# Attention and experts on eight cores: two-bank maxima, maxima rows in the exponentials' ring, a third built pair, roots on GpSimd, late weight splits

## The chip, the cores and the metric

One Trainium2 chip, 8 cores, each with its own 512 of the 4096 tokens; nothing passes between the cores. The time is device microseconds of the slowest core. In the texts PE is TensorE, DVE VectorE, ACT ScalarE, POOL GpSimd; SP is SyncE, which issues all DMAs.

## The reference

```python
# x: (4, 1024, 128); H = 16 heads of 8
x = x + attention(layernorm(x))      # its own layernorm inside, then q, k, v; softmax over all 1024 keys
u = layernorm(x)
xn = u * rsqrt(mean(u * u) + eps) * g
h_s = sum over 2 shared experts of gelu(xn @ W1 + b1) @ W2 + b2          # hidden 512
scores = sigmoid(u @ centroids)                                          # 8 routed experts
gpk, i_topk = top_k(scores, 2); gk = gpk / scores.sum(-1)
x = x + u + h_s + sum over the top 2 of gk * expert(u)
```

## The kernel before

Each core reads its batch's 1024 tokens and computes keys and values for all of them, queries for its own 512. A number in float32 is split into three bfloat16 parts, and a head's scores are one bfloat16 matmul with a stack of 48 rows (six products of parts, 8 rows each). Two heads make a pair; a pair's stacks stand on partitions 8 to 55 and 72 to 119 of `qs` and `ks`. The first `BUILT` = 2 pairs are put together on TensorE with picking matrices (`build`, three matmuls each for q and for two halves of k) and copied by ScalarE (`keep_build`); the other six come by DMA: the parts are stored to DRAM (`q_scr`, `k_scr`, line 376), and SP issues four DMAs a pair (line 390). Behind them SP issues 20 DMAs of 256 KB for the experts' weights (lines 393 and 394).

Attention works in 16 units: a group of 256 queries (two tiles of 128) with one pair of heads, 4 steps each. In a step PE does: `scores` (line 1066), two matmuls of 512 keys, for a unit ahead by `LEAD` = 7 steps; `shifted` (line 1080), four matmuls that fill two banks with scores of 128 keys by 256 queries, less their maximum; `weigh` (line 1102), the exponentials times the values, of an earlier unit. VectorE takes the maximum of each bank of scores (`half_max`, line 745, one bank of 512 each, three banks in turn) and closes a unit with `whole_max` (line 749). GpSimd splits the maxima into three bfloat16 parts (`split_max`, lines 474 to 477). PE turns them into rows (`rows_of_max`, line 1116) in the bank `misc`, and ScalarE copies two sets of three rows into `qs` (`set_bias`, line 573), by which `shifted` subtracts them. ScalarE takes the exponentials (line 606). Finished outputs of two units (a quad) are copied to `o_sb` (line 578), turned on PE (`turn_o`, line 1128) and divided on VectorE (`normalise`, lines 765 and 768).

When the first group of queries is through, its norms (`norms2`, 18 parts, lines 781 to 830) go between the maxima on VectorE, one part behind each: residual, statistics, an inverse root by integer start and three rounds (lines 805 to 818), and the normalised rows `r_tok`. PE turns these (`turn_rows`, line 1137), ScalarE copies them (`take_rows`, lines 585 and 587), VectorE makes the low part (`split_rows`, line 839), and PE routes them (`route_rows`, line 1143); the gates are worked on VectorE (`work_gates`, lines 868 to 894) and go to DRAM and back.

GpSimd also splits each weight matrix into a high and a low part (`split_w`, lines 457 to 465, five operations for each of 10 experts, 50 in all): from unit 4 on four of them behind each `split_max`, the last two after unit 15.

The experts are 17 passes (`FFN`): experts 0 to 6 on the first group, 0 and 1 on the second, 7 to 9 on both, 2 to 6 on the second. A pass is 12 matmuls up (`up`, lines 1157 to 1165) and 12 down (`down`, lines 1224 to 1227); PE goes up(n+1), down(n). ScalarE does Gelu (line 627) and the high part (line 630); in passes on one group GpSimd does the high part of chunk 1 (line 503); VectorE does the low part (`low`, line 924) and gathers the pass before last (`gather`, lines 941 and 948), and GpSimd adds it up (`acc`, line 497). The norms of the second group lie on VectorE between the low parts of passes 1 to 3, and `turn_rows(1)` stands on PE behind down(3).

The order on each engine is written out by hand, with semaphores between the engines:

```python
            for u in range(2, UNITS):
                split_max(u)
                if u >= W_FROM:
                    for n in range(W_EACH * (u - W_FROM), W_EACH * (u - W_FROM + 1)):
                        split_w(n)
```

## Time and profile before

| what | us |
|---|---|
| runs, median of 3 (lowest to highest) | 190.11 (189.64 to 190.30) |
| the profiled execution's own time | 190.64 |
| its span on the slowest core (others from 186.3) | 189.1 |
| busy PE, DVE, ACT, POOL | 173.5, 156.8, 143.8, 87.0 |

A span runs from the first to the last instruction of a core. Matmuls are pipelined, so a PE that is shown busy is not always at its peak. In a timeline "x8" merges eight instructions that follow each other, and the bracket at a row's end is the idle time before it with what ended it.

### The profile page before, as it was taken

How to read it: one execution, taken by the hardware profiler on the slowest of the kernel's cores; microseconds unless marked ns; L12 is line 12 of the kernel's file. 1: busy time of each engine (PE TensorE's matmuls, PEld its weight loads, DVE VectorE, ACT ScalarE, POOL GpSimd, SP SyncE). 2: the span in 40 equal slices, each digit the busy share in tenths (PEclk: the TensorE clock that was granted, in tenths of full speed). 3: DMA queues.
4: the chain of work that ended last, by engine and by line, in shares of the span. 5: the costliest groups of instructions: out<-in, count | busy, mean ns of one | idle time of the engine just before them, and what ended most of it. 6: DMA issues, size and time to landing. Idle time of an engine off the chain costs nothing.

```text
span 189.1 us, 4435 instructions; the slowest of 8 cores (186.3 to 189.1 us)
## 1 busy us (share of the span) xinstructions
PE 173.5 (92%) x1464; PEld 98.8 (52%) x1464; DVE 156.8 (83%) x375; ACT 143.8 (76%) x321; POOL 87.0 (46%) x157
## 2 busy tenths in 40 slices
PE   6789999999979999998988998799999999999992
PEld 2246223333323333333332343379999888889991
DVE  1748898999988998999999982938987997598994
ACT  3136644999979998999776997899885979885960
POOL 7563010111378788888484788502142520044630
PEclk9969999999999999999999999999999999999999
DMA  6701923233999700000000000015000001500010
GB/s 115 208 17 43 263 79 87 90 91 83 263 280 299 298 0 0 3 2 5 0 0 3 2 0 3 0 63 165 2 0 3 0 2 46 183 0 0 0 31 28
DMA packets 9510, 13.05 MB, mean 69 GB/s; under 512 B 752, under 2 KB 5520, under 8 KB 9488
## 3 DMA queue, kind: packets, MB, share of 16 engines
q1 hardware_dynamic: 9488, 12.77, 22.8%
...
## 4 chain that ended last, share of the span: by engine, by line
PE 37%; DVE 17%; issue 12%; SPq 10%; DMA 8%; ACT 7%; POOL 5%; POOLq 1%; DVEq 0%; ACTq 0%
SPq L390 9%; PE bank L1102 6%; PE bank L1157 4%; ACT probs L606 4%; PE bank L1165 4%; PE bank L1224 4%; PE bank L1164 4%; PE bank L1226 3%; PE bank L1227 3%; DMA w_raw<-w 3%; DMA k_scr<-k_parts 3%; PE bank L1066 3%; PE bank L1080 2%; DMA x_res<-x 2%; DVE halfmax L745 2%
## 5 line engine op out<-in xcount | busy, mean ns | idle before, releaser
L745 DVE TENSOR_REDUCE halfmax<-bank 128x1 f32<-128x512 f32 x128 | 81.8, 682 | 5.9 <-PE bank L1066 4.9
L606 ACT ACTIVATE probs<-bank 128x512 f32<-128x512 f32 x128 | 68.3, 600 | 10.4 <-PE bank L1080 8.4
L924 DVE TENSOR_TENSOR hid_low<-hid,hid_high 128x256 fp32r<-128x256 f32 (+1 forms) x68 | 37.0, 569 | 9.3 <-ACT hid_high L630 8.9
L1102 PE MATMUL bank<-probs,vst 128*32 128x256 f32 x512 | 39.4, 389 | 1.4 <-ACT o_sb L578 1.3
L627 ACT ACTIVATE hid<-bank,given 128x256 f32<-128x256 f32 (+1 forms) x68 | 32.0, 517 | 6.5 <-PE bank L1165 6.5
L1066 PE MATMUL bank<-ks,qs 64*128 64x512 bf16 x128 | 31.1, 386 | 2.2 <-DVE halfmax L745 1.7
L1080 PE MATMUL bank<-qs,ks 64*128 64x256 bf16 x256 | 29.3, 270 | 0.7 <-ACT probs L606 0.4
L497 POOL TENSOR_TENSOR acc<-acc,gated 128x256 f32<-128x256 f32 (+1 forms) x11 | 11.0, 1004 | 28.4 <-DVE gated L948 28.4
L630 ACT CAST hid_high<-hid 128x256 fp32r<-128x256 f32 (+1 forms) x55 | 23.5, 463 | 0.0
L1066 PEld LDWEIGHTS bank<-ks,qs 64*128 64x128 bf16 x128 | 8.6, 92 | 26.8 <-DVE halfmax L745 12.9
L1224 PE MATMUL bank<-hid_high,w_high 128*128 128x256 f32 (+1 forms) x68 | 21.0, 309 | 0.6 <-DVE hid_low L924 0.6
L1157 PE MATMUL bank<-rT_high,w_high 128*128 128x256 f32 (+1 forms) x68 | 21.1, 311 | 0.0
L1226 PE MATMUL bank<-hid_low,w_high 128*128 128x256 f32 (+1 forms) x68 | 20.5, 302 | 0.0
L1165 PE MATMUL bank<-rT_high,w_low 128*128 128x256 f32 (+1 forms) x68 | 20.5, 302 | 0.0
L1164 PE MATMUL bank<-rT_low,w_high 128*128 128x256 f32 (+1 forms) x68 | 20.5, 301 | 0.0
L1227 PE MATMUL bank<-hid_high,w_low 128*128 128x256 f32 (+1 forms) x68 | 20.4, 299 | 0.0
L474 POOL TENSOR_TENSOR mparts<-negmax,zeros 128x4 bf16<-128x4 f32 x16 | 3.4, 214 | 35.0 <-DVE negmax L749 34.9
L1080 PEld LDWEIGHTS bank<-qs,ks 64*128 64x128 bf16 x256 | 14.2, 94 | 8.5 <-ACT probs L606 3.4
L1102 PEld LDWEIGHTS bank<-probs,vst 128*32 128x32 f32 x512 | 10.9, 108 | 14.7 <-ACT probs L606 7.4
L1010 PE MATMUL bank<-cold 128*128 128x512 bf16 x44 | 15.0, 460 | 1.9 <-DVE cold L645 1.9
L573 ACT CAST qs<-bank 3x256 bf16<-3x256 f32 x32 | 11.5, 359 | 4.6 <-PE bank L1116 4.2
L503 POOL TENSOR_SCALAR hid_high<-hid 128x256 fp32r<-128x256 f32 x13 | 6.9, 531 | 15.8 <-ACT hid L627 15.7
...
## 6 DMA issues: line engine op xcount, KB each, us to landing
...
```

The costliest lines, as they stand in the source:

```text
L606: held(A(probs[:, u % PROBS_RING, 2 * d + a, :], exp_bank(m)[:, :], ACT.Exp, scale=SCALE), s2_full, m + 1).then_inc(exp_done, 1)
L627: held(A(hid[:, n % 2, k, 0:size], up_ps[k][:, 0:size], ACT.Gelu, bias=column("b1", e * HCH + k)), up_full, HCH * n + k + 1).then_inc(gelu ...
L745: held(V.tensor_reduce(halfmax[:, u % 2, at:at + 1], max_ring[n % 3][:, :], AX.X, ALU.max), s1_full, n + 1).then_inc(half_done, 1)
L924: ins = V.tensor_tensor(hid_low[:, n % 2, k, 0:size], hid[:, n % 2, k, 0:size], hid_high[:, n % 2, k, 0:size].bitcast(F32), ALU.subtract)
L1066: held(mm(max_ring[n % 3][:, :], qs[rows, p, at:at + P], ks[rows, p, half * HALF:(half + 1) * HALF], start=True, stop=True), half_done, n ...
L1080: ins = mm(exp_bank(m)[:, i * QUERIES:(i + 1) * QUERIES], ks[rows, p, c * P:(c + 1) * P], qs[rows, p, g * QUERIES:(g + 1) * QUERIES], star ...
L1102: last = mm(o_ps[VCOLS * h:VCOLS * (h + 1), 0:QUERIES], vst[:, c, head, :], probs[:, u % PROBS_RING, c // 2 * 2 + a, at], start=(c == 0), ...
L1157: ins = mm(up_ps[k][:, 0:size], high, rT_high[:, cs], start=True, stop=False)
L1164: mm(up_ps[k][:, 0:size], high, rT_low[:, cs], start=False, stop=False)
L1165: mm(up_ps[k][:, 0:size], low, rT_high[:, cs], start=False, stop=True).then_inc(up_full, 1)
L1224: held(mm(result, high, hid_high[:, n % 2, k, 0:size], start=(k == 0), stop=False), low_done, HCH * n + k + 1)
L1226: mm(result, high, hid_low[:, n % 2, k, 0:size], start=False, stop=False)
```

## The change

It has five parts.

1. The maxima: `maxima(s)` reduces two banks (a slot, both heads of a pair) in one instruction; there are two slots, and `LEAD` is 8 steps. In a step PE does `shifted` first and `scores` behind it.
2. The rows of maxima go through the three banks of the exponentials instead of a bank of their own. PE first copies the present queries' stack into the bank (`identb` times `qs`), adds the rows, and ScalarE copies all 128 partitions back in one instruction.
3. A third pair is built on TensorE (`BUILT` = 3), a build behind each of the first six steps of scores; its picks come by a DMA for each pair. ScalarE's table for the exponentials is loaded earlier.
4. The first group's inverse roots go to GpSimd (`root_step`, 16 steps, in units 12 and 13). The outputs are turned in three lots: four quads at step 39, three at step 61, the last beside the experts. `turn_rows(0)`, `route_rows(0)` and `turn_gates(0)` move to steps 57 and 60 and behind `up(0)`; `take_gates(0)` moves behind the first Gelu; in the last unit `shifted` is no longer a step early and keeps to three banks.
5. GpSimd's weight operations: four behind the maxima of units 4 to 10, 14 and 15, two in unit 11, none in 12 and 13, and the last twelve two each behind passes 0 to 5 of the experts.

```diff
-LEAD = 7
-ROWS_AT, FIRST_ROWS_AT = 2, 11
+LEAD = 8
+ROWS_AT, FIRST_ROWS_AT = 2, 6
 WEIGH_AT = STEPS + 1
 PROBS_RING = 3
 VCOLS = P // HEADS
-LATE = CHUNKS * (UNITS - 2) + 4
 LAST_STEP = STEPS * UNITS - 1
...
+TURNS = ((0, QUADS // GROUPS), (QUADS // GROUPS, QUADS - 1), (QUADS - 1, QUADS))
+TURN_STEPS = (STEPS * (PAIRS + 1) + 3, LAST_STEP - 2)
+O_AT = TURN_STEPS[0] + LEAD
+ROWS_STEP, SCORES_STEP = LAST_STEP + 2 - LEAD, LAST_STEP + 5 - LEAD
+SLOTS = 2
+EXP_BANKS = 3
...
-BUILT = 2
+BUILT = 3
 BUILDS = 3
-BUILD_BEHIND = (1, 3, 5)
+BUILD_BEHIND = (0, 1, 2, 3, 4, 5)
...
+def max_item(s):
+    return s if s <= O_AT else s + 1
+def rows_item(u):
+    return 0 if u == 0 else CHUNKS * (u - 1) + 2 * ROWS_AT + 2 + u
+def exp_item(m):
+    u, j = divmod(m, CHUNKS)
+    return m + 1 + u + (1 if j > 2 * ROWS_AT + 1 and u + 1 < UNITS else 0)
+ROWS_BY_ITEM = {rows_item(u): u for u in range(UNITS)}
+EXP_BY_ITEM = {exp_item(m): m for m in range(CHUNKS * UNITS)}
...
-        bank = [ctx.enter_context(nc.psum_tensor(f"bank{i}", [P, HALF], F32)) for i in range(8)]
-        max_ring, exp_ring = bank[0:3], bank[3:6]
-        o_ps, misc = bank[6], bank[7]
-        exp_bank = lambda m: bank[(m - LATE) % 6] if m >= LATE else exp_ring[m % 3]
-        build_ring = (bank[3], bank[4], misc)
+        max_slot = [ctx.enter_context(nc.psum_tensor(f"slot{i}", [P, 2, HALF], F32)) for i in range(SLOTS)]
+        bank = [max_slot[i // 2][:, i % 2, :] for i in range(2 * SLOTS)]
+        bank += [ctx.enter_context(nc.psum_tensor(f"bank{i}", [P, HALF], F32))[:, :] for i in range(2 * SLOTS, 8)]
+        exp_ring = bank[4:7]
+        o_ps = misc = bank[7]
+        exp_bank = lambda m: exp_ring[exp_item(m) % EXP_BANKS]
+        rows_bank = lambda u: exp_ring[rows_item(u) % EXP_BANKS]
+        turned_o = (max_slot[(O_AT + 1) % SLOTS], max_slot[1 - max_item(LAST_STEP) % SLOTS], misc)
...
+        ROOTS_OF_UNIT = {12: range(0, 8), 13: range(8, ROOT_STEPS)}
...
+        W_OF_UNIT = {**{u: 4 for u in (*range(4, 11), 14, 15)}, 11: 2}
+        W_BESIDE = 2
...
-            pool.wait_ge(picks_here, 16)
             for p in range(BUILT):
+                pool.wait_ge(picks_here[p], 16)
                 G.tensor_scalar(pick[:, p, :, :, :], picks_in[:, p, :, :, :], 1.0, 1.0, ALU.mult, ALU.mult).then_inc(pick_ready, 1)
...
+            def root_step(i):
+                mean = moments[:, 0:GTILES, 0]
+                r, n = (lambda i: roots[:, 0, i, :]), (lambda i: norm[:, 0, i, :])
+                one, both = r(2)[:, 0:GTILES], r(2)[:, GTILES:]
+                if i == 0:
+                    ins = G.tensor_scalar(r(1), r(0), -0.5, 1.0, ALU.mult, ALU.mult)
+                elif i <= 4 * ROUNDS:
+                    step = (i - 1) % 4
+                    if step == 0:
+                        ins = G.tensor_tensor(r(3), r(2), r(2), ALU.mult)
+                    elif step == 1:
+                        ins = G.tensor_tensor(r(4), r(3), r(1), ALU.mult)
+                    elif step == 2:
+                        ins = G.tensor_scalar(r(3), r(4), 1.5, 1.0, ALU.add, ALU.mult)
+                    else:
+                        ins = G.tensor_tensor(r(2), r(3), r(2), ALU.mult)
+                elif i == 4 * ROUNDS + 1:
+                    held(G.tensor_scalar(r(3)[:, 0:GTILES], mean, -1.0, 1.0, ALU.mult, ALU.mult), root_done, i).then_inc(root_done, 1)
+                    return
+                elif i == 4 * ROUNDS + 2:
+                    held(G.tensor_tensor(n(0), r(3)[:, 0:GTILES], both, ALU.mult), root_done, i)
+                    G.tensor_tensor(n(2), r(3)[:, 0:GTILES], one, ALU.mult)
+                    G.tensor_scalar(n(1), one, 1.0, 1.0, ALU.add, ALU.mult)
+                    G.tensor_tensor(n(3), r(0)[:, GTILES:], both, ALU.mult).then_inc(root_done, 1)
+                    return
+                else:
+                    ins = G.tensor_tensor(n(4), n(3), one, ALU.mult)
+                held(ins, *((ln2_step, FIRST_NORMS - 2) if i == 0 else (root_done, i))).then_inc(root_done, 1)
+            weights = 0
             for u in range(2, UNITS):
                 split_max(u)
-                if u >= W_FROM:
-                    for n in range(W_EACH * (u - W_FROM), W_EACH * (u - W_FROM + 1)):
-                        split_w(n)
-            for n in range(W_EACH * (UNITS - W_FROM), W_STEPS * EXPERTS):
-                split_w(n)
+                for i in ROOTS_OF_UNIT.get(u, ()):
+                    root_step(i)
+                for n in range(weights, weights + W_OF_UNIT.get(u, 0)):
+                    split_w(n)
+                weights += W_OF_UNIT.get(u, 0)
...
+                for w in range(weights + W_BESIDE * n, min(weights + W_BESIDE * (n + 1), W_STEPS * EXPERTS)):
+                    split_w(w)
...
+            A(loaded[:, 1:2], zeros[:, 0:1], ACT.Exp)
...
-                for at in (0, SIDE):
-                    held(nc.scalar.copy(qs[at:at + PARTS, p, g * QUERIES:(g + 1) * QUERIES], misc[at:at + PARTS, 0:QUERIES]),
-                         mrows_full, u + 1).then_inc(bias_set, 1)
+                held(nc.scalar.copy(qs[:, p, g * QUERIES:(g + 1) * QUERIES], rows_bank(u)[:, 0:QUERIES]),
+                     mrows_full, u + 1).then_inc(bias_set, 1)
...
+            def maxima(s):
...
+                held(V.tensor_reduce(halfmax[:, u % 2, :, tile, half], max_slot[max_item(s) % SLOTS][:, :, :], AX.X, ALU.max),
+                     s1_full, 2 * (s + 1)).then_inc(half_done, 1)
...
+            def normalise(i):
+                first, end = TURNS[i]
+                g, j, heads = first // (QUADS // GROUPS), first % (QUADS // GROUPS), HEADS * (end - first)
+                o = turned_o[i] if i < 2 else turned_o[i][:, 0:QUERIES].rearrange("p (t n) -> p t n", t=GTILES)
+                o = o[:, :, 0:heads * VCOLS].rearrange("p t (h c) -> p t h c", h=heads)
+                sums = rsum[:, :, 0:heads].unsqueeze(3)
+                held(V.reciprocal(sums, o[:, :, :, DH:DH + 1]), t_full, i + 1).then_inc(rsum_done, 1)
+                y = y_all[:, g * GTILES:(g + 1) * GTILES, HEADS * DH * j:HEADS * DH * j + heads * DH].rearrange("p t (h d) -> p t h d", h=heads)
+                held(V.tensor_tensor(y, o[:, :, :, 0:DH], sums.to_broadcast([P, GTILES, heads, DH]), ALU.mult),
...
+            for s in range(STEPS * UNITS):
+                maxima(s)
+                if s % STEPS == STEPS - 1:
+                    whole_max(s // STEPS)
+                if s == O_AT:
+                    normalise(0)
+                if 0 <= s - O_AT - 1 < FIRST_NORMS // 2:
+                    for part in range(2 * (s - O_AT - 1), 2 * (s - O_AT)):
                         norms2(0, part)
-                    if (u, j) == (UNITS - 2, 0):
-                        split_rows(0)
-                    elif (u, j) == (UNITS - 2, 2):
-                        take_scores(0)
+                elif s == LAST_STEP - 2:
+                    norms2(0, NORM_PARTS - 2)
+            split_rows(0)
+            take_scores(0)
             for part in range(GATE_STEPS[0]):
-                if part in (GATE_STEPS[0] // 2, GATE_STEPS[0] // 2 + 1):
-                    normalise(QUADS - 2, part - GATE_STEPS[0] // 2)
                 work_gates(0, part)
+                if part == GATE_STEPS[0] // 2:
+                    normalise(1)
             norms2(0, NORM_PARTS - 1)
...
+                for a in range(2):
+                    rows = slice(SIDE * a, SIDE * (a + 1))
+                    ins = mm(max_slot[max_item(s) % SLOTS][:, a, :], qs[rows, p, at:at + P], ks[rows, p, half * HALF:(half + 1) * HALF],
+                             start=True, stop=True)
+                    if a == 0:
+                        if s == O_AT + 2:
+                            held(ins, norm_done, 1)
+                        else:
+                            held(ins, half_done, s if s == O_AT + 1 else s - 1)
+                    ins.then_inc(s1_full, 1)
...
+            def freed(ins, item):
+                last = item - EXP_BANKS
+                if last in ROWS_BY_ITEM:
+                    return held(ins, bias_set, ROWS_BY_ITEM[last] + 1)
+                if last in EXP_BY_ITEM:
+                    return held(ins, exp_done, EXP_BY_ITEM[last] + 1)
+                return ins
...
+                pe.wait_ge(split_done, u + 1)
+                if u == 0:
+                    pe.wait_ge(built, BUILT * BUILDS)
+                g, p = divmod(u, PAIRS)
+                freed(mm(rows_bank(u)[:, 0:QUERIES], identb[:], qs[:, p, g * QUERIES:(g + 1) * QUERIES], start=True, stop=False),
+                      rows_item(u))
                 for t in range(GTILES):
-                    last = mm(misc[:, t * P:(t + 1) * P], mparts[:, u % 2, t, :], identb[:], start=True, stop=True)
-                    if t == 0:
-                        held(last, split_done, u + 1)
+                    last = mm(rows_bank(u)[:, t * P:(t + 1) * P], mparts[:, u % 2, t, :], identb[:], start=False, stop=t == GTILES - 1)
...
+            def turn_o(i):
+                first, end = TURNS[i]
+                pe.wait_ge(o_copied, end)
+                if i < 2:
+                    pe.wait_ge(half_done, (O_AT, LAST_STEP + 1)[i])
...
                 pe.wait_ge(r_ready, g + 1)
+                if g == 0:
+                    pe.wait_ge(half_done, LAST_STEP + 1)
                 for t in range(GTILES):
...
+                        held(ins, *((rT_ready, 1), (route_step, 1), (norm_done, 2), (norm_done, 2))[k])
...
+            for s in range(LEAD):
+                scores(s)
+                if s in BUILD_BEHIND:
+                    build(BUILDS + BUILD_BEHIND.index(s))
+                else:
+                    if s == BUILD_BEHIND[-1] + 1:
+                        pe.wait_ge(v_ready, 2)
+                    keep_warm(WARM_MAXIMA, bank[6])
+                if s == FIRST_ROWS_AT:
                     rows_of_max(0)
             for u in range(UNITS):
...
+                    shifted(u, d)
+                    if s + LEAD <= LAST_STEP:
+                        scores(s + LEAD)
+                    if d == ROWS_AT and u < UNITS - 1:
                         rows_of_max(u + 1)
                     if s == LAST_STEP:
                         up(0)
-                    for i in range(weighed(s), weighed(s + 1)):
-                        weigh(*divmod(i, TILES))
+                        turn_gates(0)
+                    else:
+                        for i in range(weighed(s), weighed(s + 1)):
+                            weigh(*divmod(i, TILES))
                     if s < WEIGH_AT:
                         keep_warm(WARM_STEP, o_ps)
-                    if d == ROWS_AT and u < UNITS - 2:
-                        rows_of_max(u + 1)
-                    if d == STEPS - 1 and u % 2 == 1 and 1 < u < UNITS - 1:
-                        turn_o(u // 2 - 1)
-                    elif (u, d) == (UNITS - 1, 0):
-                        turn_o(QUADS - 2)
-                    if (u, d) == (UNITS - 3, 0):
-                        pe.wait_ge(bias_set, 2 * (u + 1))
+                    if s in TURN_STEPS:
+                        turn_o(TURN_STEPS.index(s))
+                    elif s == ROWS_STEP:
                         turn_rows(0)
-                    elif (u, d) == (UNITS - 2, 1):
-                        pe.wait_ge(norm_done, QUADS - 2)
+                    elif s == SCORES_STEP:
                         route_rows(0)
-                    elif (u, d) == (UNITS - 1, 2):
-                        pe.wait_ge(norm_done, QUADS - 1)
-                        turn_gates(0)
-            for i in range(weighed(LAST_STEP + 1), TILES * QUADS):
+            for i in range(weighed(LAST_STEP), TILES * QUADS):
                 weigh(*divmod(i, TILES))
```

## Rows read from the trace of the kernel before

**Rows 1.** the profile's page, part 1: busy us, share of the span, instructions
```profile
PE 173.5 (92%) x1464; PEld 98.8 (52%) x1464; DVE 156.8 (83%) x375; ACT 143.8 (76%) x321; POOL 87.0 (46%) x157
```

**Rows 2.** busy us of each engine, first experts (stretch; length; PE, PEld, DVE, ACT, POOL)
```profile
130.00:135.00 5.00, 5.00 (x45) 5.00 (x44) 4.78 (x23) 4.63 (x14) 1.16 (x2) 1.00 0.04 11
```

**Rows 3.** timelines in attention, VectorE, ScalarE, PE (start us, us, engine, line, operation)
```profile
66.05 4.92 DVE L745 TENSOR_REDUCE halfmax<-bank 128x1 f32<-128x512 f32 x8
70.89 0.15 DVE L749 TENSOR_REDUCE negmax<-halfmax 128x4 f32<-128x8 f32 x1
70.96 3.50 DVE L745 TENSOR_REDUCE halfmax<-bank 128x1 f32<-128x512 f32 x5
...
31.50 3.38 ACT L606 ACTIVATE probs<-bank 128x512 f32<-128x512 f32 x6 [1.50 <-PE bank L1080]
...
67.54 0.75 ACT L573 CAST qs<-bank 3x256 bf16<-3x256 f32 x2
68.31 2.06 ACT L606 ACTIVATE probs<-bank 128x512 f32<-128x512 f32 x4
...
60.60 0.39 PE L1066 MATMUL bank<-ks,qs 64*128 64x512 bf16 x2
60.83 0.38 PE L1080 MATMUL bank<-qs,ks 64*128 64x256 bf16 x4
61.14 0.64 PE L1102 MATMUL bank<-probs,vst 128*32 128x256 f32 x8
...
67.22 0.28 PE L1116 MATMUL bank<-identb,mparts 128*128 128x128 bf16 x2
```

**Rows 4.** timeline of GpSimd (POOL), units 4 to 11
```profile
51.27 0.69 POOL L457 TENSOR_SCALAR w_high<-w_raw,given 128x512 fp32r<-128x512 f32 x1 [1.74 <-DMA w_raw<-w]
...
56.19 0.21 POOL L477 TENSOR_TENSOR mparts<-mrest,mparts 128x4 bf16<-128x4 f32 x1
...
57.78 0.69 POOL L457 TENSOR_SCALAR w_high<-w_raw,given 128x512 fp32r<-128x512 f32 x1 [0.17 <-POOL w_low L465]
...
66.08 0.21 POOL L474 TENSOR_TENSOR mparts<-negmax,zeros 128x4 bf16<-128x4 f32 x1 [0.58 <-DVE negmax L749]
...
66.95 0.21 POOL L477 TENSOR_TENSOR mparts<-mrest,mparts 128x4 bf16<-128x4 f32 x1
...
88.60 0.22 POOL L477 TENSOR_TENSOR mparts<-mrest,mparts 128x4 bf16<-128x4 f32 x1
```

**Rows 5.** timeline of SP's issues, the stack DMAs, first and last rows of 12
```profile
26.21 1.64 SPq L390 DMA_DIRECT2D qs<-q_scr  x2
...
43.41 1.43 SPq L390 DMA_DIRECT2D ks<-k_scr  x2
```

**Rows 6.** a stretch of windows (columns as in rows 2), then VectorE and GpSimd
```profile
88.00:105.00 17.00, 14.53 (x139) 4.90 (x142) 17.00 (x49) 12.30 (x26) 10.77 (x21) 1.00 0.01 2
...
95.80 1.12 DVE L816 SCALAR_TENSOR_TENSOR roots<-roots 128x4 f32<-128x4 f32 x1
...
95.64 1.26 POOL L461 TENSOR_TENSOR w_low<-w_raw,w_high 128x512 fp32r<-128x512 f32 x1
```

**Rows 7.** timelines at the end of attention, VectorE, then ScalarE
```profile
113.35 0.16 DVE L749 TENSOR_REDUCE negmax<-halfmax 128x4 f32<-128x8 f32 x1
...
120.17 1.26 DVE L886 TENSOR_TENSOR pairs<-pairs 128x128 f32<-128x128 f32 x1
...
124.46 0.84 ACT L627 ACTIVATE hid<-bank,given 128x256 f32<-128x256 f32 x2
```

**Rows 8.** timelines among the experts, VectorE, GpSimd, PE
```profile
137.35 0.60 DVE L830 TENSOR_SCALAR r_tok<-x_res,roots,norm 128x128 f32<-128x128 f32 x2
...
140.65 0.77 DVE L924 TENSOR_TENSOR hid_low<-hid,hid_high 128x256 fp32r<-128x256 f32 x1
...
139.74 1.39 POOL L497 TENSOR_TENSOR acc<-acc,gated 128x256 f32<-128x256 f32 x1 [2.68 <-DVE gated L948]
...
138.10 0.41 PE L1137 MATMUL bank<-ident,r_tok 128*128 128x128 f32 x2
```

169 lines of the change are left out of this document (62 added, 107 removed).

## The prediction, made before the changed kernel was run

> **What bounds the kernel now.** I read the page's busy shares first [rows 1]: PE leads with 92% of the span, yet in attention its matmuls overlap each other and wait, so I split the span into stages. The experts (from 124.5 us on) are TensorE's: PE is busy 5.00 of 5 us there, and VectorE 4.78 of 5 in the first of them [rows 2]. Whatever starts the experts earlier is worth its full length, and whatever delays TensorE inside them costs its full length.
>
> Attention goes in 16 units of 4 steps. VectorE's maxima come every 0.604 us ((4.92-0.69)/7 for eight of them), so with its `whole_max` a unit costs 5.0 us. ScalarE's exponentials come every 0.487 us ((2.06-0.60)/3), with a bias pair of 0.75 us some 4.8 us a unit. A PE step from 60.60 on is 0.23 for scores, 0.31 shifted and 0.64 weighing, of which 0.07 overlaps what follows, 1.10 in all; a unit is 4.8 us with its rows of maxima and half a turn [rows 3]. The measured unit is longer than all three: `split_max` ends at 67.16 and, four units on, at 88.82, 5.41 us each. The engine that fills that is GpSimd [rows 4]. From 51.27 on it alternates one `split_max` (four tiny operations, 1.03 us) with four of the 50 weight operations, of which a weight has three of up to 0.69 and two of 1.26 us [rows 6], 0.17 apart: 5.4 us for five, 4.3 for four, 5.3 us a unit. The rows-of-maxima matmul starts 0.06 us after `split_max` ends (67.16, PE at 67.22). Before that GpSimd stands 1.74 us for the first weight, which lands late because SP first issues 24 stack DMAs from 26.21 to 44.84, one every 0.73 us [rows 5]. Behind it, from 88 to 105 us, VectorE is busy 17.00 of 17 us and PE 14.5: the first group's norms sit between its maxima, and a tiny root operation there took 1.12 us, ending (96.92) where a GpSimd subtraction ends (96.90) [rows 6].
>
> **The change, part by part.**
> (a) *Third pair built on TensorE.* SP issues 20 stack DMAs, not 24: 4 x 0.73 = 2.93 us earlier [rows 5]; the stores carry 80 rows instead of 96, for which I estimate 0.3 us. First weight 3.2 us earlier, bounds 2.5 (builds that delay the stores' data) and 4.0. The three builds take the place of warmers. The picks' third DMA and one more `pick` on GpSimd lie before anything waits for it; uncovered they would cost about one operation, 0.8 us.
> (b) *Two-bank maxima, one bias copy.* 64 reductions of 1024 for 128 of 512. `whole_max`, with 8 elements, takes 0.07 us from its start to the next one's (70.89 to 70.96 [rows 3]); I take that as the fixed part, so 0.604 is 0.07 and 0.534 for 512 elements; then 1.14 us each and 4.6 us a unit instead of 5.0; bounds 1.14 and 1.21 (twice the old). The bias pair becomes one copy, half of 0.75: ScalarE 4.4 us a unit. PE gains one 256-column matmul a unit and loses the turns: 4.8 us. All are below GpSimd's 5.3, which this does not touch. The first exponential, at 31.50 now [rows 3], should come 2 us earlier (eight double steps of 1.2 us from 20.5, not fourteen single ones with warmers), and the units before unit 4 go 0.3 us faster; but the rows of unit 5 wait behind four weight operations that wait for the DMA. They come not 3.5 to 5 us but (a)'s 3.2 us earlier (56.40 becomes 53.2 [rows 4]). **Term 1: -3.2.**
> (c) *Units 5 to 11*, where GpSimd still has four weight operations each: from 56.40 to 88.82 six units, 32.4 us. Of these GpSimd waited about 1.2 us for maxima (0.58 at 66.08 and lesser ones). The waits go; the rest is its own work. **Term 2: -1.2** (bounds 0 and -1.2).
> (d) *Roots on GpSimd, one turn for four quads.* From the rows of unit 11 (88.82) to the last `whole_max` (113.51 [rows 7]) were 24.7 us. VectorE is the limit here again: 17 maxima (steps 47 to 63) of 1.14 = 19.4, four `whole_max` 0.3, the wide normalise with its wait for eight transposes on PE, which hold the next scores, 1.5, norm parts 0 to 5 2.0, the two rows of r_tok (0.60 [rows 8]) with a wait for GpSimd 1.0: 24.2 us. But it starts at the scores that PE issues in step 39, three steps ahead of unit 11's rows, 2.5 us earlier: 21.7 remain. The 19 root operations, at a quarter of `split_max` each (0.26 us and more), 5 us, have units 12 and 13 of GpSimd, which hold no weights, behind 9 us of maxima; uncovered they would hold `r_tok` at step 61, and behind it the rows, the route and the gates. **Term 3: -3.0** (bounds -1 and -4.5).
> (e) *Last maximum to first Gelu*, 113.51 to 124.46 [rows 7]. Now `turn_rows(0)` waits for all maxima and stands ahead of steps 58 to 63 on PE (0.5); then ScalarE has the two copies of rows 0.8, a bias and an output copy 0.8, twelve exponentials 5.9, PE's route, wide turn and four weighings stand between its inputs for 1.7 of their length, and the table load 1.3: 11.0 us, as before. The gates' chain is some 2 us shorter, since GpSimd is idle by then (a `pairs` product of 128 elements took 1.26 us beside it [rows 7]), and `take_gates` comes behind the first Gelu: it hides. **Term 4: 0** (bounds -1.5 and +1.5).
> Sum to the experts: **-7.4 us.**
> (f) *Twelve weight operations beside experts 0 to 5*, two behind each: five subtractions of 1.26 and seven others of 0.69 at most, 11.2 us of GpSimd. In the rows an operation of one of these engines waits for the other's to end: a `hid_low` took 0.77 us while GpSimd's `acc` ran, and that `acc` 1.39 us behind VectorE's [rows 8]. Ahead of group 1's `r_tok` fall the operations of experts 0 to 3, 7.3 us. VectorE has some 1.7 us idle in these 12 us and about 1.2 us of work on statistics and PSUM, which I take as free; so `r_tok` comes 4.4 us late. Late next is PE, which has no slack: `turn_rows(1)` starts at 138.10, r_tok ended at 137.95 [rows 8], and up(5), down(4) stand behind it. Of the last four operations (3.9 us) I add 1.5, the rest fits VectorE's idle time. **Term 5: +5.9.** Bounds +1 (they fall in gaps) and +9 (nearly all block, and GpSimd's own `hid_high` comes late behind them); I take the middle, since VectorE is 95% busy there.
>
> By the Trainium skill, page "SBUF — State Buffer", section "Who interferes with whom", a VectorE instruction with two SBUF inputs contends with a GpSimd instruction that reads SBUF, and the first to issue has the shared port for its whole length. The trace agrees: 1.12 us ended with GpSimd's operation in rows 6. The rule speaks against (f); by it each `hid_low` can be blocked, which leads to the upper bound.
>
> **Sum.** The profiled execution took 190.64 us, 1.5 beyond its span of 189.1; 190.64 - 7.4 + 5.9 = 189.1. It lies 0.5 above the median of the runs, 190.11, so 188.6.
>
> **Rivals.**
> *R1, the splits nearly hide* (term 5 about +1.5). For: VectorE's operations queued back to back held GpSimd (1.39 us) rather than the other way round, and PE's order has one `up` of cover in front of each `down`. Against: `hid_high` of the next expert is queued behind the splits, so they can't be put off, and r_tok has no cover. 190.1 - 7.4 + 1.5 = 184.2; chance 0.28.
> *R2, slower than before: the blocked norms.* One place, the norms of group 1 beside experts 0 to 3: if every weight operation there blocks in full, each with a hand-over of 0.2 us, and delays `hid_high`, term 5 is +9; with a gain before it at its lower end, 5.5, that gives 193.6. It decides from a VectorE loss of 7.4 us on. For: 4.78 of 5 us busy. Against: GpSimd's later pairs wait for Gelus that are late too. Chance 0.24.
> *R3, the change does not do what it says:* two-bank maxima and cheaper rows win nothing, because weight operations pace attention, and the roots only move: -4 before the experts, and term 5 takes it back, 190 to 192; chance 0.10.
> *The forecast*, with -7.4 and +5.9 off by 1 to 2 in sum: 186.6 to 190.6, chance 0.38.
>
> **Numbers.** The range is 183.5 to 192.5: it takes in R1 and R3 and leaves out R2's larger part, under 2 in 10. A difference below 0.3% (0.6 us) can't be told from none here. Faster: R1's 0.28 and 0.30 of the forecast, 0.58. Same: 0.05 of the forecast, 0.07 of R2 and R3, 0.12. Slower: 0.30.
>
> **What would show it.** The first weight operation near 48 us and the rows of unit 5 near 53; GpSimd without waits in units 5 to 10; maxima every 1.14 to 1.2 us, the last near 106; the first Gelu near 117. Then in experts 0 to 5 `hid_low` in the mean well above 0.42 us, weight operations above 0.69 and 1.26, and PE idle in front of `turn_rows(1)` for 3 to 6 us. I am wrong if PE stays at 5.0 of 5 there (R1), if the reductions take clearly over 1.21 us, if the roots end after step 61's maxima, if PE stands long at `turn_o(0)` or `turn_rows(0)`, or if such a pause brings the granted clock below 1.0 among the experts.

## The result, and the profile of the changed kernel

The changed kernel takes 187.48 us (median of 4 runs, 187.29 to 189.06); the kernel before took 190.21 beside it on the same chip. The ratio is 0.990, with a 95% interval of 0.986 to 0.993: faster by 1%. Ratios here and below leave out executions in which one die ran longer at a lower clock; times in us are medians of all. The profiled execution took 187.42 us with a span of 185.9 on its slowest core (183.4 to 185.9 over the eight).

The small net change is the sum of two large ones. The table takes the median over the eight cores of each profile; medians don't add up exactly, because cores differ by up to 2.3 us in when their maxima begin.

| us, median of 8 cores, by the starts of `whole_max` | before | after | difference |
|---|---|---|---|
| `whole_max` of unit 0 | 26.34 | 23.32 | -3.0 |
| units 1 to 5 | 27.20 | 24.03 | -3.2 |
| units 6 to 11 | 32.31 | 30.27 | -2.0 |
| units 12 to 15 (norms) | 26.21 | 22.64 | -3.6 |
| last maximum to the first Gelu | 11.10 | 12.34 | +1.2 |
| first Gelu to the end | 64.70 | 70.95 | +6.25 |

Three rows hold something besides the kernel: stretches of some cores in which TensorE was granted 0.50 of its clock, the lower of its two levels (1.2 GHz, not 2.4).

- Five of the eight cores before had one from about 11 us on, two after; the first two windows below show core 7 and core 1 before. Cores without it have the `whole_max` of unit 0 at 25.03 before and 23.32 after (medians), so the kernels differ there by 1.7 us, not 3.0.
- Four cores before had one within units 12 to 15 that cost 0.45 us, none after.
- Three cores after had one between the last maximum and the first Gelu. They take 13.83 to 13.91 us there, the other five 12.34; in later versions of the changed kernel it was two to six of the eight. The last two windows show core 6 and core 7. Just before, from 103 to 106 us, PE was busy 2.38 of 3 us on both, so these rows don't tell why one fell and the other did not.

The quickest cores, which had none of these, reach the first Gelu 9.1 us earlier than before (121.6, now 112.5). The columns below are those of rows 2; the granted clock stands third from the end.

```profile
11.00:14.00 3.00, 3.00 (x8) 1.39 (x7) 0.92 (x2) 0.60 (x1) 2.67 (x3) 0.53 0.00 0
11.00:14.00 3.00, 3.00 (x11) 1.50 (x10) 1.67 (x3) 1.37 (x2) 3.00 (x3) 1.00 0.00 0
...
107.00:109.00 2.00, 2.00 (x19) 0.96 (x12) 1.45 (x7) 0.56 (x2) 0.00 (x0) 0.50 0.00 0
107.00:109.00 2.00, 2.00 (x30) 1.12 (x26) 1.62 (x8) 0.79 (x3) 0.00 (x0) 1.00 0.00 0
```

Of the page, here are the rows for VectorE and PE: busy time, share of the span and instructions, then groups with busy time, mean ns and the idle time ahead of them.

```profile
PE 170.9 (92%) x1475; PEld 99.8 (54%) x1477; DVE 151.8 (82%) x287; ACT 140.9 (76%) x308; POOL 91.0 (49%) x177
...
L817 DVE TENSOR_REDUCE halfmax<-slot 128x2 f32<-128x1024 f32 x64 | 74.9, 1218 | 2.2 <-PE slot L1133 2.0
...
L992 DVE TENSOR_TENSOR hid_low<-hid,hid_high 128x256 fp32r<-128x256 f32 (+1 forms) x68 | 39.9, 613 | 12.4 <-ACT hid_high L705 9.9
```

PE's share is again 92% [rows 1], so the page alone says nothing of what happened. GpSimd's timeline on the slowest core shows the first weight operation at 45.77 (51.27 before [rows 4]), with 0.19 us of waiting for its DMA where there were 1.74, and unit 5's `split_max` ending at 50.7 (56.4 before):

```profile
45.36 0.22 POOL L518 TENSOR_TENSOR mparts<-mrest,mparts 128x4 bf16<-128x4 f32 x1
45.77 0.69 POOL L498 TENSOR_SCALAR w_high<-w_raw,given 128x512 fp32r<-128x512 f32 x1 [0.19 <-DMA w_raw<-w]
...
50.51 0.22 POOL L518 TENSOR_TENSOR mparts<-mrest,mparts 128x4 bf16<-128x4 f32 x1
...
81.42 0.22 POOL L518 TENSOR_TENSOR mparts<-mrest,mparts 128x4 bf16<-128x4 f32 x1
...
87.56 0.21 POOL L515 TENSOR_TENSOR mparts<-negmax,zeros 128x4 bf16<-128x4 f32 x1 [3.94 <-DVE negmax L822]
...
95.71 0.20 POOL L552 TENSOR_TENSOR norm<-norm,roots 128x2 f32<-128x2 f32 x1
```

The roots on GpSimd end at 95.9, and `r_tok` on VectorE starts at 99.11: they are covered. On VectorE a `whole_max` row closes each unit; read the differences of their starts. Unit 12, with the wide normalise and six norm parts, takes 7.73 us, units 13 and 14 take 4.72 and 4.73, and four maxima stand merged in 4.61 us:

```profile
79.59 0.16 DVE L822 TENSOR_REDUCE negmax<-halfmax 128x4 f32<-128x8 f32 x1
...
87.32 0.16 DVE L822 TENSOR_REDUCE negmax<-halfmax 128x4 f32<-128x8 f32 x1
87.40 4.61 DVE L817 TENSOR_REDUCE halfmax<-slot 128x2 f32<-128x1024 f32 x4
92.04 0.16 DVE L822 TENSOR_REDUCE negmax<-halfmax 128x4 f32<-128x8 f32 x1
...
96.77 0.16 DVE L822 TENSOR_REDUCE negmax<-halfmax 128x4 f32<-128x8 f32 x1
...
102.23 0.16 DVE L822 TENSOR_REDUCE negmax<-halfmax 128x4 f32<-128x8 f32 x1
```

ScalarE's timeline at the end of attention has one gap, 1.21 us for shifted scores; PE's shows why: a double lot of weighing (1.07) and `turn_o(1)` (0.87) stand ahead of them:

```profile
110.85 1.08 ACT L681 ACTIVATE probs<-bank 128x512 f32<-128x512 f32 x2 [1.21 <-PE bank L1161]
...
114.57 0.47 ACT L700 ACTIVATE hid<-slot,given 128x256 f32<-128x256 f32 x1
```
```profile
108.61 1.07 PE L1181 MATMUL bank<-probs,vst 128*32 128x256 f32 x16
109.61 0.87 PE L1209 MATMUL slot<-ident,o_sb 128*128 128x128 f32 x6
110.42 0.39 PE L1161 MATMUL bank<-qs,ks 64*128 64x256 bf16 x4
```

The loss is in the experts. Windows of the slowest core give PE busy 3.62 of 5 us, then a granted clock of 0.73, then 4.16 busy and a clock of 0.66; before, PE was busy 5.00 of 5 at full clock from 125 to 145:

```profile
120.00:125.00 5.00, 3.62 (x25) 3.17 (x24) 4.90 (x17) 2.47 (x7) 2.94 (x4) 0.93 0.65 210
125.00:130.00 5.00, 5.00 (x34) 5.00 (x34) 4.08 (x14) 3.22 (x9) 2.58 (x3) 0.73 0.00 0
...
135.00:140.00 5.00, 4.16 (x31) 3.54 (x29) 2.60 (x5) 1.17 (x4) 3.79 (x6) 1.00 0.01 3
140.00:145.00 5.00, 4.74 (x24) 4.49 (x25) 3.64 (x12) 4.74 (x15) 3.79 (x5) 0.66 0.01 2
```

The place can be followed from engine to engine. A `hid_low` that needs 0.41 us takes 1.51, and ends 0.28 behind GpSimd's `w_low` beside it (123.19, 122.91); PE waits 1.16 for it in the middle of down(1). A root operation on four elements takes 1.25 beside a later `w_low` and ends with it (128.74, 128.72). Later GpSimd's own `hid_high` stands behind `acc` and two weight operations until 137.60. VectorE, GpSimd, PE:

```profile
121.68 1.51 DVE L992 TENSOR_TENSOR hid_low<-hid,hid_high 128x256 fp32r<-128x256 f32 x1
...
127.49 1.25 DVE L884 SCALAR_TENSOR_TENSOR roots<-roots 128x4 f32<-128x4 f32 x1
...
131.57 0.60 DVE L899 TENSOR_SCALAR r_tok<-x_res,roots,norm 128x128 f32<-128x128 f32 x2
```
```profile
121.65 1.26 POOL L502 TENSOR_TENSOR w_low<-w_raw,w_high 128x512 fp32r<-128x512 f32 x1
...
127.26 1.46 POOL L506 TENSOR_TENSOR w_low<-w_raw,w_high 128x512 fp32r<-128x512 f32 x1
...
136.34 1.29 POOL L502 TENSOR_TENSOR w_low<-w_raw,w_high 128x512 fp32r<-128x512 f32 x1
137.60 0.40 POOL L576 TENSOR_SCALAR hid_high<-hid 128x256 fp32r<-128x256 f32 x1
```
```profile
121.82 0.28 PE L1298 MATMUL bank<-hid_high,w_low 128*128 128x256 f32 x1
123.25 0.39 PE L1295 MATMUL bank<-hid_high,w_high 128*128 128x256 f32 x1 [1.16 <-DVE hid_low L992]
...
132.32 0.41 PE L1218 MATMUL bank<-ident,r_tok 128*128 128x128 f32 x2 [0.39 <-DVE r_tok L899]
```

The clock is not the cause of the loss. Core 0 of the same execution kept clock 1.00 in every window and shows the same pauses, below; its experts take 70.6 us, those of the slowest core 71.3.

```profile
120.00:125.00 5.00, 3.60 (x27) 3.14 (x26) 5.00 (x17) 2.55 (x8) 2.35 (x3) 1.00 0.44 138
...
135.00:140.00 5.00, 3.84 (x25) 2.93 (x23) 2.36 (x6) 1.51 (x6) 3.79 (x5) 1.00 0.00 0
```

### The profile page after: what moved, and what is told of

The parts are those of the page before. It is cut to its first block, busy times and chain, and to the rows that moved or that the text cites. A ratio compares the mean times of both kernels' runs of the same rounds, so it can differ in the third digit from the quotient of the medians.

```text
span 185.9 us, 4304 instructions; the slowest of 8 cores (183.4 to 185.9 us)
## 1 busy us (share of the span) xinstructions
PE 170.9 (92%) x1475; PEld 99.8 (54%) x1477; DVE 151.8 (82%) x287; ACT 140.9 (76%) x308; POOL 91.0 (49%) x177
## 4 chain that ended last, share of the span: by engine, by line
PE 62%; DVE 14%; ACT 9%; issue 7%; DMA 3%; POOL 2%; POOLq 0%; DVEq 0%; SPq 0%; ACTq 0%
PE bank L1181 15%; PE bank L1161 10%; PE slot L1133 6%; ACT probs L681 5%; PE slot L1240 4%; DVE hid_low L992 4%; PE slot L1248 3%; PE bank L1295 3%; PE slot L1247 3%; PE bank L1298 3%; PE bank L1297 3%; PE bank L1111 3%; DMA x_res<-x 3%; PE bank L1077 2%; PE bank L1193 2%
## 5 line engine op out<-in xcount | busy, mean ns | idle before, releaser
L817 DVE TENSOR_REDUCE halfmax<-slot 128x2 f32<-128x1024 f32 x64 | 74.9, 1218 | 2.2 <-PE slot L1133 2.0
L681 ACT ACTIVATE probs<-bank 128x512 f32<-128x512 f32 x128 | 69.5, 599 | 8.7 <-PE bank L1161 5.0
L700 ACT ACTIVATE hid<-slot,given 128x256 f32<-128x256 f32 (+1 forms) x68 | 32.1, 512 | 10.4 <-PE slot L1248 10.2
L1133 PE MATMUL slot<-ks,qs 64*128 64x512 bf16 x128 | 25.5, 378 | 0.8 <-DVE halfmax L817 0.8
L1240 PE MATMUL slot<-rT_high,w_high 128*128 128x256 f32 (+1 forms) x68 | 22.1, 325 | 0.1
L1248 PE MATMUL slot<-rT_high,w_low 128*128 128x256 f32 (+1 forms) x68 | 21.4, 315 | 0.0
L1247 PE MATMUL slot<-rT_low,w_high 128*128 128x256 f32 (+1 forms) x68 | 21.4, 314 | 0.0
L1295 PEld LDWEIGHTS bank<-hid_high,w_high 128*128 128x128 f32 x68 | 13.4, 197 | 5.0 <-DVE hid_low L992 4.2
L1240 PEld LDWEIGHTS slot<-rT_high,w_high 128*128 128x128 f32 x68 | 13.7, 201 | 1.6 <-ACT hid L700 0.7
L1248 PEld LDWEIGHTS slot<-rT_high,w_low 128*128 128x128 f32 x68 | 13.9, 204 | 0.5
L1247 PEld LDWEIGHTS slot<-rT_low,w_high 128*128 128x128 f32 x68 | 13.8, 204 | 0.5
```

What stands on the lines that cost most here:

```text
L681: held(A(probs[:, u % PROBS_RING, 2 * d + a, :], exp_bank(m), ACT.Exp, scale=SCALE), s2_full, m + 1).then_inc(exp_done, 1)
L700: held(A(hid[:, n % 2, k, 0:size], up_ps[k][:, 0:size], ACT.Gelu, bias=column("b1", e * HCH + k)), up_full, HCH * n + k + 1).then_inc(gelu ...
L817: held(V.tensor_reduce(halfmax[:, u % 2, :, tile, half], max_slot[max_item(s) % SLOTS][:, :, :], AX.X, ALU.max), s1_full, 2 * (s + 1)).the ...
L1133: ins = mm(max_slot[max_item(s) % SLOTS][:, a, :], qs[rows, p, at:at + P], ks[rows, p, half * HALF:(half + 1) * HALF], start=True, stop=True)
L1240: ins = mm(up_ps[k][:, 0:size], high, rT_high[:, cs], start=True, stop=False)
L1247: mm(up_ps[k][:, 0:size], high, rT_low[:, cs], start=False, stop=False)
```

## The experiments

Two numbers serve in all of them: *attention*, from one `whole_max` to another, and *experts*, from the first Gelu to the end of the span, each as a median over the eight cores where no core is named. They are read next to the ratio of times to the kernel before, since they say where a difference lies.

**The late splits taken out of the experts; stand-ins in their place.** The first version moves the weight operations of the experts into units 11 to 15; the next two add to it ten stand-ins beside experts 1 to 5, two each, on GpSimd's queue and on data that nothing reads any more. One kind only writes, the other reads and writes; the lengths are alike (memsets of 1.32 and 0.73 us, a subtraction of 1.44 and a conversion of 0.68).

```diff
-        W_OF_UNIT = {**{u: 4 for u in (*range(4, 11), 14, 15)}, 11: 2}
+        W_OF_UNIT = {**{u: 4 for u in (*range(4, 11), 14)}, 11: 5, 12: 1, 13: 1, 15: 11}
...
+                G.memset(flat[:, 0:1440 if i in (2, 4) else 760], 0.0)
...
+                    G.tensor_tensor(flat[:, 0:512], flat[:, 1024:1536], flat[:, 1536:2048], ALU.subtract)
+                    G.tensor_scalar(flat[:, 0:512], flat[:, 1024:1536], 1.0, 1.0, ALU.mult, ALU.mult)
```

> The changed kernel with no weight operation beside the experts: the twelve go into GpSimd's waits of attention, three more in unit 11, one each in 12 and 13, seven more behind unit 15 (where it stood idle for 7.8 us). Blocking theory (the splits beside the experts cost what the prediction's term 5 says, 5.9 us, and more with the clock): the experts become as short as before the change, the granted clock stays at 1.00 between 120 and 145 us, total 180 to 182 us. Rival (the experts are slow for another reason, for instance because the second group's norms come too close behind an earlier start): the experts stay some 6 us longer and the total stays within 1 us of 187.4. A cost that either could add: the seven operations behind unit 15 run beside the gates on VectorE, up to 2 us if the gates are on the path.

> r1_gaps with ten stand-ins beside experts 1 to 5, two each, as long as the weight operations (0.69 and 1.27 us) but memsets, which read nothing; they overwrite padding and values of v that nobody reads any more. If VectorE is blocked because GpSimd holds what both need to read, this costs nothing, within 1 us of r1_gaps. If it is GpSimd's queue that is late (hid_high behind the splits), or if any GpSimd operation blocks VectorE, it costs 5 to 7 us over r1_gaps, like the changed kernel.

> The same ten stand-ins, but conversions and subtractions of 512 elements that read and write the memory of v, as the weight operations do. Both theories: 5 to 7 us over r1_gaps, granted clock below 1.00 in some stretch of experts 1 to 5. Only if the order of the weight operations or their semaphores mattered would it stay near r1_gaps.

On the chip of these runs TensorE was granted about 0.84 of its clock on most cores, for the kernel before too (198.82 us), so they are compared among themselves alone: 195.57 us without late splits, 196.88 with the writing stand-ins (+1.3), 198.94 with the reading ones (+3.4). The fourth run of that chip put the twelve splits beside passes 4 to 9:

```diff
-                for w in range(weights + W_BESIDE * n, min(weights + W_BESIDE * (n + 1), W_STEPS * EXPERTS)):
+                for w in () if n < 4 else range(weights + W_BESIDE * (n - 4), min(weights + W_BESIDE * (n - 3), W_STEPS * EXPERTS)):
```

> The changed kernel with its twelve weight operations beside experts 4 to 9 instead of 0 to 5, so none falls beside the second group's norms. The prediction's step (r_tok of the second group comes late and PE stands at turn_rows(1)) wants most of the loss to go, since VectorE has idle time later: 182 to 184.5 us. If each operation costs wherever it lies, it stays at 187 us, or grows, since the gates of the second group lie there.

It took 197.42, 1.8 more than without late splits. On its core 0, at clock 1.00, PE was busy 5.00 of 5 from 115 to 130 and 3.94, 4.60, 4.25 and 4.68 in the four windows behind: the pause moves with the splits and doesn't go. There `r_tok` of the second group comes 11.4 us behind up(1), nearly as before the change (11.1), and yet the experts take 69.2 us on this core, against 70.6 on the changed kernel's core 0 and 64.7 before the change. So a late `r_tok`, the path of my fifth term, is not needed for most of the price.

The three were run again on another chip, at full clock (the kernel before: 190.86):

> The kernel of r1_gaps once more, since its first chip granted TensorE a clock near 0.84 throughout. Blocking theory: experts as short as before the change, granted clock 1.00 between 115 and 150 us, 180 to 182 us at full clock, 5.5 to 7 us under the changed kernel. Rival: within 1 us of 187.4.

> The kernel of r2_memset once more, for the same reason. At the low clock it was 1.3 us over r1_gaps and the reading stand-ins 3.4 us. Reads block, writes do not: 0 to 1.5 us over r5_gaps_again (the queue's part alone). Any GpSimd operation blocks: as much as the reading stand-ins, 5 us or more.

> The kernel of r3_reads once more: 4 to 7 us over r5_gaps_again by the blocking theory, with a pause of PE before the second down of expert 1 to 3 and a stretch of lower granted clock behind it; the same as the memsets by the queue theory.

| version | us | ratio to before (95%) | experts |
|---|---|---|---|
| the changed kernel | 187.48 | 0.990 (0.986 to 0.993) | 70.95 |
| no late splits | 183.41 | 0.958 (0.951 to 0.965) | 64.9 |
| and ten writing stand-ins | 186.31 | 0.978 (0.971 to 0.986) | 67.2 |
| and ten reading stand-ins | 189.00 | 0.990 (0.985 to 0.996) | 70.0 |

The changed kernel was not run again beside these three, so compare the ratios. Without late splits the experts take 64.9 us, nearly as before the change (64.7): the 6.0 us between 70.9 and 64.9 come from these twelve operations. The last of the eleven splits behind unit 15 ends some 1 us into the experts. PE is busy 5.00 of 5 us where the changed kernel had its first pause (slowest core; 4.91 and 4.69 in the windows from 135 to 145):

```profile
120.00:125.00 5.00, 5.00 (x45) 5.00 (x44) 4.33 (x19) 4.14 (x13) 1.17 (x2) 1.00 0.68 210
125.00:130.00 5.00, 5.00 (x45) 5.00 (x44) 4.46 (x23) 4.57 (x14) 0.81 (x2) 1.00 0.00 0
```

Writing stand-ins cost 2.3 us of the experts, reading ones 5.1. So nearly half of the price is paid by any operation of that length, and the rest comes with reading. Cores 1 and 2 of each profile, whose clock stayed at 1.00 in the experts but for their last few us, tell what the first half is. With the writing stand-ins nothing on VectorE takes longer there (the 18 small operations from `roots` to `norm` last 3.2 us in sum, as without stand-ins, `hid_low` 0.45 in the mean, not 0.46), and yet the experts take 66.5 us, not 64.3. GpSimd's sixth `hid_high`, queued behind the stand-ins and `acc`, starts 18.4 us behind the first Gelu, not 16.3. With the reading ones the 18 operations last 5.8 to 6.1 us, and the experts take 69.5. The timelines show both; first VectorE, then GpSimd, of the version with reading stand-ins, where an integer root operation on four elements takes 1.24 us and ends as the stand-in's 1.44 end:

```profile
123.84 1.24 DVE L889 TENSOR_SCALAR roots<-roots 128x4 int32<-128x4 int32 x1
```
```profile
123.61 1.44 POOL L570 TENSOR_TENSOR vst<-vst 128x512 f32<-128x512 f32 x1
```

With memsets such waits are rarer (one on each of five cores, whose 18 operations last 4.2 us in sum), but not absent: the one below ends at 125.28, the memset beside it at 125.26, so an operation that only writes can hold VectorE too. The `hid_low` behind it starts 0.07 us later and ends with it; VectorE lost some 0.7 us in all.

```profile
124.26 1.02 DVE L887 TENSOR_SCALAR roots<-roots 128x4 int32<-128x4 int32 x1
```
```profile
123.94 1.32 POOL L569 MEMSET vst<- 128x1440 f32 x1
```

By the Trainium skill, page "SBUF — State Buffer", section "Who interferes with whom", a VectorE instruction with two SBUF inputs contends with a GpSimd instruction that reads SBUF and not with one that only writes, while `tensor_scalar`, in its two-port modes, can contend with GpSimd too. The runs agree: the `hid_low` of 1.51 us (two inputs) stood beside a reading operation, `hid_low` took no longer in the mean with memsets, and the wait beside a memset began with a `tensor_scalar`.

**Three weight operations a unit instead of four.** Does GpSimd pace attention, as my second term had it?

```diff
-        W_OF_UNIT = {**{u: 4 for u in (*range(4, 11), 14, 15)}, 11: 2}
+        W_OF_UNIT = {**{u: 3 for u in range(4, 11)}, 11: 5, 12: 1, 13: 1, 14: 4, 15: 11}
```

> r5_gaps_again with three weight operations a unit instead of four in units 4 to 10, and the seven freed ones beside experts 0 to 3. If GpSimd's four operations pace attention (the prediction's view, 5.15 us a unit in the changed kernel with GpSimd never idle), the rows of unit 11 come 1.5 to 2 us earlier, a unit being 4.8 to 4.9 us, and the experts lose 3 to 4 us beside them: 2 us over r5_gaps_again in all. If PE and the exponentials pace it, the rows of unit 11 come within 0.5 us of before.

It took 185.75 us, ratio 0.972 (0.965 to 0.979). GpSimd now has spare time in each unit, as its timeline shows, and units 6 to 11 take 30.17 us, against 30.27 with four. GpSimd does not pace attention in the changed kernel. It is near to it: with four it has no wait in units 6 to 11, its `split_max` starts 0.3 to 1.3 us behind the `whole_max` it needs instead of 0.24, and PE takes up the result 0.25 us behind it at the least. The seven operations that moved beside experts 0 to 3 cost 3.8 us (experts 68.7), 0.5 each, as the twelve do (6.0).

```profile
58.16 0.21 POOL L515 TENSOR_TENSOR mparts<-negmax,zeros 128x4 bf16<-128x4 f32 x1 [1.23 <-DVE negmax L822]
...
63.05 0.21 POOL L515 TENSOR_TENSOR mparts<-negmax,zeros 128x4 bf16<-128x4 f32 x1 [0.90 <-DVE negmax L822]
```

**The third pair alone**, in the kernel before:

```diff
-BUILT = 2
+BUILT = 3
-BUILD_BEHIND = (1, 3, 5)
+BUILD_BEHIND = (1, 2, 3, 5, 7, 9)
```

> The kernel before with one part of the change: the third pair of group 0 is built on TensorE too (three pairs built, 20 stack DMAs instead of 24), maxima, rows, norms, roots and weights as before. Theory A (the first weight held attention back, as term 1 says): the first weight operation comes 3 to 5.5 us earlier (at 46 to 48 us, not 51.3), split_max(5) 3 to 5 us earlier than 56.40, the last whole_max and the total 3 us earlier or somewhat less: ratio to before 0.98 to 0.988. Theory B (the late weight only shared its time with other bounds, and attention's early pace is set by the maxima at 5.0 us a unit): the first weight comes earlier all the same, but split_max(5) moves by under 1.5 us and the total by under 1 us: ratio 0.995 to 1.003.

It took 189.63 us beside 190.71, ratio 0.995 (0.991 to 0.999): 1 us, not 3. On the cores without a stretch of low clock at the start, the last maximum of unit 5 comes 0.8 us earlier than before (51.4 for 52.2) and that of unit 0 not at all. GpSimd finds its first weights there when it reaches them (no wait from 48.84 to 49.02), yet units keep the rhythm of the kernel before, 5.04 and 5.71 us in turn. VectorE's rows:

```profile
58.40 0.15 DVE L750 TENSOR_REDUCE negmax<-halfmax 128x4 f32<-128x8 f32 x1
...
64.12 0.15 DVE L750 TENSOR_REDUCE negmax<-halfmax 128x4 f32<-128x8 f32 x1
...
69.16 0.15 DVE L750 TENSOR_REDUCE negmax<-halfmax 128x4 f32<-128x8 f32 x1
...
74.88 0.15 DVE L750 TENSOR_REDUCE negmax<-halfmax 128x4 f32<-128x8 f32 x1
```

That rhythm is the finding. 5.04 is VectorE's eight maxima and its `whole_max` (4.92 and 0.07 [rows 3]); 5.71 is a unit in which PE turns a quad and VectorE normalises it: the maxima wait for scores that stand behind the turn (0.27 us below), and `normalise` adds two instructions. The kernel before has the same two numbers from unit 7 on (65.85, 70.89, 76.60, 81.64, 87.35 are its `whole_max`). I had read 5.41, their mean, as GpSimd's. VectorE, then PE, in the kernel before:

```profile
74.72 1.29 DVE L745 TENSOR_REDUCE halfmax<-bank 128x1 f32<-128x512 f32 x2 [0.27 <-PE bank L1066]
75.93 0.20 DVE L765 RECIPROCAL rsum<-bank 128x8 f32<-128x8 f32 x1
```
```profile
73.96 0.41 PE L1128 MATMUL bank<-ident,o_sb 128*128 128x128 f32 x2
74.30 0.39 PE L1066 MATMUL bank<-ks,qs 64*128 64x512 bf16 x2
```

**One-bank maxima in the changed kernel:**

```diff
-                held(V.tensor_reduce(halfmax[:, u % 2, :, tile, half], max_slot[max_item(s) % SLOTS][:, :, :], AX.X, ALU.max),
-                     s1_full, 2 * (s + 1)).then_inc(half_done, 1)
+                for a in range(2):
+                    last = held(V.tensor_reduce(halfmax[:, u % 2, a, tile, half:half + 1], max_slot[max_item(s) % SLOTS][:, a, :], AX.X, ALU.max),
+                                s1_full, 2 * s + 1 + a)
+                last.then_inc(half_done, 1)
```

> The changed kernel with each reduction of two banks (128x1024) taken as two of one bank (128x512), 128 of them again. Theory A (my term 2 and 3: maxima only bound the stretch of the norms): units 5 to 10 go at the same 5.15 us, the stretch from unit 11's rows to the last maximum gets 17 x 0.07 = 1.2 us longer; total +1 to +1.5 us over the changed kernel, ratio to before 0.995 to 1.0. Theory B (two-bank maxima are what moved attention from 5.41 to 5.15 us a unit): VectorE fills its units again, 5.0 us and its waits, units go at 5.3 to 5.4 us; total +3 us or more, ratio above 1.005.

It took 189.67 us, ratio 0.996 (0.993 to 0.998), 0.006 or 1.1 us above the changed kernel. By stages: units 1 to 5 take 24.88 instead of 24.03, units 6 to 11 30.16 (30.27 with two banks), units 12 to 15 23.50 instead of 22.64. So two-bank maxima are worth 1.7 us of attention, in units 1 to 5 and 12 to 15, of which 0.5 is lost again by the first Gelu; in units 6 to 11 they are worth nothing. With one-bank maxima a unit of 4.98 us is followed by another of 4.97 and none of 5.71, since turn and normalise no longer stand in every second unit. No run moved them alone; that they made the 5.71 is read from the rows of the kernel before. The changed kernel with one-bank maxima:

```profile
60.33 0.16 DVE L824 TENSOR_REDUCE negmax<-halfmax 128x4 f32<-128x8 f32 x1
60.41 4.86 DVE L818 TENSOR_REDUCE halfmax<-slot 128x1 f32<-128x512 f32 x8
65.31 0.16 DVE L824 TENSOR_REDUCE negmax<-halfmax 128x4 f32<-128x8 f32 x1
...
70.28 0.16 DVE L824 TENSOR_REDUCE negmax<-halfmax 128x4 f32<-128x8 f32 x1
```

**The roots back on VectorE**, in the changed kernel, and once more with all weights in attention:

```diff
-        FIRST_NORMS = 6
+        FIRST_NORMS = 16
...
-                for i in ROOTS_OF_UNIT.get(u, ()):
-                    root_step(i)
```

and the second version also

```diff
-        W_OF_UNIT = {**{u: 4 for u in (*range(4, 11), 14, 15)}, 11: 2}
+        W_OF_UNIT = {**{u: 4 for u in range(4, 15)}, 15: 6}
```

> The changed kernel with group 0's roots back on VectorE among the maxima (19 small operations, two norm parts behind each of eight maxima), GpSimd without them in units 12 and 13. Theory A (term 3: the roots cost VectorE its time in the stretch that it bounds): the last maximum comes 2 to 4 us later than in the changed kernel, relative to split_max(11), and the total rises by as much: ratio to before 0.998 to 1.01. Theory B (VectorE's waits take them in, or they are under 0.1 us each): last maximum under 1 us later, total within 0.7 us of the changed kernel, ratio 0.985 to 0.993.

> The changed kernel with the roots on VectorE as in the run before, and all weight operations in attention: four behind each of units 4 to 14, six behind unit 15, none beside the experts. It asks what the roots' place on GpSimd is worth when the weights need that room. Theory A (the roots on VectorE cost 2 to 4 us wherever the weights are, and the weights' reads block them too): 2 to 5 us slower than the changed kernel with the weights moved into units 11 to 15 and the roots on GpSimd (ratio 0.958 there), ratio to before 0.97 to 0.985. Theory B (roots hide in the waits of VectorE): ratio 0.95 to 0.965, a version at least as good.

With the late splits it took 190.36 us, ratio 0.999 (0.997 to 1.001): 0.009 or 1.8 us more than the changed kernel. Units 12 to 15 take 25.76 us instead of 22.64, and 0.8 of that comes back by the first Gelu (11.56 behind the last maximum, not 12.34). The root operations last 0.16 us each; what they cost is that they come in pairs behind a maximum, where the next one starts 1.47 us behind the last, not 1.15, and that `r_tok` now meets GpSimd's weights of unit 14 (1.57 us for its two instructions, 0.60 otherwise). With all weights in attention it took 186.51, ratio 0.979 (0.976 to 0.982): the experts are whole (64.6), but units 12 to 15 take 27.39, against 23.62 in the version without late splits and with the roots on GpSimd. So the roots' place is worth 1.8 us where the late splits stay, and 4 us (0.979 against 0.958) lie between the two versions without them; these differ also in where the weights lie (four in each of units 11 to 14 instead of 5, 1, 1 and 4), which no run separates from the roots. The best version of all runs is the one without late splits and with the roots on GpSimd: its ratio of 0.958 is some 3% below the changed kernel's 0.990.

## Where the prediction was right, and where it was not

The predicted time was 188.6 us and the measured one is 187.48, with the sign and the two opposed sums as forecast: -9.4 to the first Gelu where -7.4 was put (123.42 to 114.00), +6.25 in the experts where +5.9 was put. The terms did less well than their sum. At the prediction's own marks, slowest core before against slowest after, terms 1 to 5 came to -5.7, -1.5, -3.9, +1.2 and +6.6, against -3.2, -1.2, -3.0, 0 and +5.9. Two of the causes were wrong and the errors partly cancelled, so that the total is 1.1 us off is in part luck.

**Term 1 (-3.2): nearly twice that, and the cap was wrong.** On the slowest core the rows of unit 5 came 5.7 us earlier, outside the bounds of (a) and above the 3.5 to 5 us that it had set aside. SP's first weight DMA went out 4.7 us earlier (40.18, 44.88 before), not 3.2, and most of the wait of 1.74 us did go, but the third pair alone brings 1 us. Over the cores without the low clock, 1.7 us lie ahead of unit 0's last maximum and 3.2 in units 1 to 5, of which 0.85 are the two-bank maxima and 0.8 the third pair; the rest comes with the other parts of the change, which no run separates. I had these in hand ("the first exponential should come 2 us earlier") and capped them with the first weight's DMA. That cap was seen on one core. On six of the eight the kernel before waited at most 0.71 us for its first weight, on two 1.74 and 1.96; unit 6 took 5.05 us in the median and 6.31 on the slowest core.

**Term 2 (-1.2): the gain came, -2.0, by another mechanism.** "The engine that fills that is GpSimd" is the sentence that failed. GpSimd had waits in half of the units, which I put down as 1.2 us of loss in its own rhythm. The alternation of 5.04 and 5.71 us in VectorE's rows was the sign that I missed by dividing over four units; with three weight operations a unit nothing changed, and with one-bank maxima nothing changed. What went is the turn and normalise of every second unit, 0.67 us each, three of them in six units: 2.0 us. What holds a unit at 5.03 to 5.05 now is not settled: on PE, idle time is put to the exponentials (19.0 us of its weight loads over attention), ScalarE in turn waits for PE, and in the stretch from 60 to 70 us PE is shown busy 9.80 us of 10, VectorE 9.55 and ScalarE 9.32, with three weight operations as with four. PE is part of it: on the first chip, with a granted clock of 0.81 through attention, the same units took 5.58 us. Whether the ring of three banks, which now carries the rows too, is the other part, no run asks.

**Term 3 (-3.0): right, -3.6 (-3.4 on cores that kept their clock).** The roots hide in units 12 and 13 as written, the maxima cost 1.13 to 1.15 us, and the experiment puts 3.1 us on the roots.

**Term 4 (0): +1.2.** Its middle was wrong by one wait on ScalarE. The table load, gates and routes hid as forecast, but `turn_o(1)` with a double lot of weighing delays the shifted scores of the last steps but one. The bound of +1.5 held it on five cores; on the three with the low clock behind the last maximum it was +2.8, outside the bound, and the prediction looked for a lower clock among the experts alone.

**Term 5 (+5.9): the size is right, 6.1 to 6.3, and the way there half right.** `r_tok` came 4.8 us late against up(1) (11.1 us behind it before, 15.9 after), where 4.4 was forecast. But PE did not stand in front of `turn_rows(1)` for 3 to 6 us: that wait was 0.39, and 1.1 at most on the other cores. The lateness had been taken by PE earlier, at down(1), since a blocked `hid_low` is late for PE at once, and on this core by the low clock behind that pause. `hid_high` late in GpSimd's queue comes on top. By the stand-ins reading explains a little more than half; the queue, which I had kept for the upper bound alone, is the rest. The clock fell after the pauses, as the last warning said, at a cost of some 0.7 us (71.3 on the two cores with two such stretches, 70.6 on the three with none).

Rival R1 (the splits nearly hide) is refuted by the experts' time, R2 missed both its sums (a gain of 9.4, not 5.5, and a fifth term of 6.3, not 9), though the delay by `hid_high` that it named is real, and R3's premise, weights pace attention, is refuted by the run with three a unit.
